# Four graph layers in one kernel: every engine's order of work within a step rearranged

## The diff under test

No operation is added or taken away and none changes its engine; waits move with their operations. In each kind of step the order of the calls in the engines' programs is changed. Loops over k are written out. The core of the diff, TensorE first:

```diff
                 def gat_step(g):                      # TensorE
-                    if exists(n):
-                        bias_values(n)
                     if not begun:
                         broadcast_scores(g, 3)
                     if exists(n):
+                        bias_values(n)
+                    if exists(n):
                         transpose_th(n)
                     start_half(g, 0)
+                    sum_head(g, 0)
                     broadcast_scores(g, 4)
-                    sum_head(g, 0)
                     if exists(n):
                         scores(n)
                         gate_part(n, 0, 0)
-                    sum_head(g, 1)
                     if exists(n):
                         gate_part(n, 0, 1)
-                    sum_head(g, 2)
                     if exists(n):
                         gate_part(n, 0, 2)
+                    sum_head(g, 1)
+                    sum_head(g, 2)
                     broadcast_scores(g, 5)
...
                     broadcast_scores(g, 8)
+                    broadcast_scores(g, 9)
                     sum_head(g, 6)
-                    broadcast_scores(g, 9)
                     sum_head(g, 7)
...
                     sum_head(g, 9)
+                    if exists(n):
+                        broadcast_scores(n, 1)
                     if project_ahead:
                         values_part(ahead, 1, 2)
                     elif queries_ahead:
                         project_q(ahead, (2,))
-                    if exists(n):
-                        broadcast_scores(n, 1)
                 def att_step(g):                      # TensorE
                     project_q(n, (0,))
+                    project_q(n, (1,))
                     if finish:
                         transpose_probs(g, 0)
-                    project_q(n, (1,))
...
                     project_k(n, (1,))
+                    project_k(n, (2,))
                     attend(g, 0)
-                    project_k(n, (2,))
                     transpose_probs(g, 2)
+                    transpose_probs(g, 3)
                     attend(g, 1)
-                    transpose_probs(g, 3)
...
                     project_v(n, 1, 0)
-                    if finish:
-                        project_out(b, 0, 1)
+                    attend(g, 2)
                     project_v(n, 1, 1)
-                    attend(g, 2)
                     transpose_probs(g, 4)
                     attend(g, 3)
                     transpose_probs(g, 5)
                     project_v(n, 1, 2)
+                    if finish:
+                        project_out(b, 0, 1)
...
-                    attend(g, 4)
                     if finish:
                         project_out(b, 1, 2)
+                    attend(g, 4)
                     attend(g, 5)
                 def att_to_gat(g):                    # TensorE, its second half
                     score_pair(g, 2)
+                    pe.wait_ge(y_ready.sem, y_ready.at(b))
+                    transpose_th(n)
                     attend(g, 2)
                     attend(g, 3)
+                    transpose_probs(g, 4)
                     gate_part(n, 0, 0)
+                    transpose_probs(g, 5)
+                    scores(n)
                     gate_part(n, 0, 1)
                     gate_part(n, 0, 2)
-                    pe.wait_ge(y_ready.sem, y_ready.at(b))
-                    transpose_th(n)
-                    transpose_probs(g, 4)
-                    transpose_probs(g, 5)
-                    scores(n)
-                    gate_part(n, 1, 0)
                     attend(g, 4)
                     relative_scores(n)
+                    gate_part(n, 1, 0)
...
                 def gat_step(g):                      # ScalarE
+                    if not exists(n):
+                        exp_end(0)
                     if is_gat(b):
                         exp_z(b)
                     if exists(n):
+                        gate_scale(g)
+                    else:
+                        exp_end(1)
+                    if exists(n):
                         exp_gd(n)
-                    if not exists(n):
-                        exp_end(0)
                     if exists(b) and is_att(b):
                         normalise_apply(b)
                     elif is_gat(b) and is_gat(older):
                         normalise_apply(older)
-                    if exists(n):
-                        gate_scale(g)
-                    else:
-                        exp_end(1)
...
                 def gat_step(g):                      # VectorE
                     if exists(n):
                         max_targets(n)
-                    if done:
-                        add_eps(done)
-                    weights(g, 4)
                     if exists(n):
                         split_sd(n)
                         place_max(n)
                     if done:
+                        add_eps(done)
+                    weights(g, 4)
+                    weights(g, 5)
+                    if done:
                         normalise_shift(done)
-                    weights(g, 5)
                     if is_gat(b):
                         elu(b)
                 def att_step(g):                      # VectorE
-                    keep_probsT_lo(g, 0)
                     if is_gat(b):
                         invert_sums(b)
-                    keep_probsT_lo(g, 1)
                     if is_att(b):
                         normalise_shift(b.prev())
+                    keep_probsT_lo(g, 0)
+                    keep_probsT_lo(g, 1)
                     keep_q_lo(n)
...
                     max_scores(n, 0)
-                    max_scores(n, 1)
                     if is_att(b):
                         add_residual(b)
+                    max_scores(n, 1)
                 def att_to_gat(g):                    # VectorE
+                    keep_probsT_lo(g, 0)
                     normalise_shift(b.prev())
-                    keep_probsT_lo(g, 0)
...
+                    normalise_shift(b)
                     keep_probsT_lo(g, 4)
                     keep_probsT_lo(g, 5)
-                    normalise_shift(b)
+                    split_sd(n)
                     max_targets(n)
                     place_max(n)
-                    split_sd(n)
                 def end_step(g):                      # VectorE
                     weigh_half(g, 0)
+                    invert_half(0)
+                    divide_half(0)
                     weights(g, 6)
                     weights(g, 7)
                     elu(b)
-                    invert_half(0)
-                    weights(g, 8)
-                    divide_half(0)
-                    weights(g, 9)
+                    elu_half(0)
                     normalise_rows(older)
                     add_eps(older)
-                    elu_half(0)
+                    weights(g, 8)
+                    weights(g, 9)
...
                     stats_half(0)
-                    normalise_shift(b)
...
                     nc.vector.tensor_tensor(half_of(end_y, 1), half_of(end_z, 1), half_of(kept_heads, 1), ALU.add)\
                         .then_inc(end_y_ready[1], 1)
+                    normalise_shift(b)
```

More of the change, by code:

```diff
@@ L703, in values @@
                     for t in range(NT):
-                        for k in range(KC):
-                            values_part(g, t, k)
+                        values_part(g, t, 0)
+                        values_part(g, t, 1)
+                        values_part(g, t, 2)
                 def transpose_th(g):
@@ L1058, in first @@
                         pe.wait_ge(lo_ready.sem, lo_ready.at(g.next()))
-                        for k in range(KC):
-                            values_part(g.next(), 0, k)
+                        values_part(g.next(), 0, 0)
+                        values_part(g.next(), 0, 1)
+                        values_part(g.next(), 0, 2)
                         broadcast_scores(g, 2)
@@ L1063, in first @@
                         pe.wait_ge(pick_copied[1], 1)
-                        for k in range(KC):
-                            values_part(g.next(), 1, k)
+                        values_part(g.next(), 1, 0)
+                        values_part(g.next(), 1, 1)
+                        values_part(g.next(), 1, 2)
                     gat_step(g)
@@ L1094, in gat_to_att @@
                         elif h in (4, 5):
-                            for k in range(KC):
-                                project_v(n, h - 4, k)
+                            project_v(n, h - 4, 0)
+                            project_v(n, h - 4, 1)
+                            project_v(n, h - 4, 2)
                         elif h == 6:
@@ L1104, in att_to_gat @@
                     n, b, ahead = g.next(), g.prev(), g.next().next()
+                    pe.wait_ge(v_ready.sem, v_ready.at(g))
+                    values_part(n, 0, 0)
                     transpose_probs(g, 0)
```

(155 more changed lines are left out.)

33 lines of the change are left out of this document (7 added, 26 removed).

## The computation

```python
# x: (32, 256, 384) float32, adj: (32, 256, 256) bool
h = einsum('bnd,ade->bane', x, W); th = tanh(h)                       # GAT
attn = einsum('bane,aeo->bano', th, w_src) + swapaxes(einsum('bane,aeo->bano', th, w_dst), 2, 3)
attn = softmax(where(~adj, -999, where(attn >= 0, attn, 0.2 * attn)))
out = elu(concat_heads(attn @ h + b)); gate = sigmoid(x @ H_w.T + H_b)
gat = gate * out + (1 - gate) * x
...
p = softmax(q @ k.T / sqrt(64) + where(adj, 0, -9e15))                # attention
att = concat_heads(p @ v) @ Wf + bf
...
x = layernorm(x + layer(x))                                           # four times
```

## Where the time went without the edit

| | |
|---|---|
| time, median of 3 runs (lowest to highest) | 355.92 us (354.79 to 358.5) |
| profiled execution, its own time | 356.47 us |
| its span on the slowest core (7) | 354.9 us, the others 351.3 to 353.3 |
| TensorE matmuls busy | 302.7 us (85%) |
| VectorE busy | 275.0 us (77%) |
| ScalarE busy | 208.6 us (59%) |
| GpSimd busy | 198.2 us (56%) |
| chain that ended last, by engine | PE 56%, DVE 20%, ACT 8%, issue 8%, POOL 4%, DMA 3% |

### One profiled run, no edit

The page is one execution under the profiler, slowest core; times in us unless marked ns, Lnnn a source line. Parts: engine busy times, 40 slices in busy tenths (PEclk is TensorE's granted clock), DMA queues, the critical chain, the costliest instruction groups (busy, mean ns, idle before and its releaser), DMA issues.

```text
span 354.9 us, 8475 instructions; the slowest of 8 cores (351.3 to 354.9 us)
## 1 busy us (share of the span) xinstructions
PE 302.7 (85%) x3350; PEld 232.4 (65%) x3350; DVE 275.0 (77%) x610; ACT 208.6 (59%) x357; POOL 198.2 (56%) x159
## 2 busy tenths in 40 slices
PE   5688989988978889989887898899999999998620
PEld 5456777777757567776565566677777778786410
DVE  0854778996886797777966555688898989899995
ACT  2456687682637767867476464567656565664322
POOL 4537687799711650220202304659877685959981
PEclk9899999999999999999999899999999999999855
DMA  7327400040000000000000300000000000001012
GB/s 172 102 72 227 151 3 4 1 136 2 2 1 2 1 2 2 3 2 0 2 2 4 134 0 3 2 1 2 3 3 4 1 3 3 3 4 46 0 39 94
DMA packets 9846, 10.96 MB, mean 31 GB/s; under 512 B 3242, under 2 KB 9680, under 8 KB 9808
## 3 DMA queue, kind: packets, MB, share of 16 engines
q1 hardware_dynamic: 8704, 8.87, 8.3%
q10 hardware_dynamic: 1104, 1.57, 1.5%
HBM read 8.71 MB, written 1.57 MB: 29 GB/s over the span
## 4 chain that ended last, share of the span: by engine, by line
PE 56%; DVE 20%; ACT 8%; issue 8%; POOL 4%; DMA 3%; POOLq 0%; DVEq 0%; SPq 0%; ACTq 0%
PE ps_h L747 7%; PE ps_o L789 6%; PE ps_b L762 6%; PE ps_h L873 5%; PE ps_t L258 5%; PE ps_o L779 4%; PE ps_t L723 4%; DVE buf_a L1571 3%; PE ps_h L250 3%; PE ps_h L252 3%; PE ps_h L251 3%; DVE probsT L1695 3%; DMA x<-in_x 2%; PE ps_b L933 2%; PE ps_o L949 1%
## 5 line engine op out<-in xcount | busy, mean ns | idle before, releaser
L1571 DVE SCALAR_TENSOR_TENSOR buf_a<-ps_b,maskT 128x512 f16<-128x512 f32 x144 | 95.4, 681 | 20.7 <-PE ps_b L762 19.4
L789 PE MATMUL ps_o<-buf_b,buf_a 128*128 128x66 f16 x1152 | 57.0, 194 | 4.9 <-DVE buf_a L1571 4.8
L789 PEld LDWEIGHTS ps_o<-buf_b,buf_a 128*128 128x128 f16 x1152 | 51.7, 98 | 11.1 <-DVE buf_a L1571 5.9
L762 PE MATMUL ps_b<-s_parts,pick 128*128 128x256 f16 x288 | 55.2, 276 | 4.1 <-DVE buf_a L1571 2.5
L289 POOL TENSOR_TENSOR rstd<-var_eps,minus_half 128x2 f32<-128x2 f32 x15 | 10.9, 728 | 65.8 <-DVE var_eps L283 65.5
L2018 POOL TENSOR_TENSOR h_sb<-h_sb,D 128x768 f32<-128x768 f32 x12 | 19.5, 1622 | 35.5 <-ACT b_node L1267 35.5
L527 POOL TENSOR_TENSOR w_lo<-w_stage,w_hi 128x384 f16<-128x384 f32 x24 | 24.8, 1064 | 20.9 <-ACT w_stage L518 20.9
L250 PE MATMUL ps_h<-w_hi,x_hi 128*128 128x384 f16 x96 | 31.3, 327 | 4.0 <-DVE w_lo L486 1.8
L762 PEld LDWEIGHTS ps_b<-s_parts,pick 128*128 128x128 f16 x288 | 24.7, 98 | 14.6 <-DVE buf_a L1571 4.1
L252 PE MATMUL ps_h<-w_hi,x_lo 128*128 128x384 f16 x96 | 31.3, 326 | 0.0
L251 PE MATMUL ps_h<-w_lo,x_hi 128*128 128x384 f16 x96 | 31.3, 326 | 0.0
(11 more groups left out here) (165 smaller groups left out, 825.7 us busy)
## 6 DMA issues: line engine op xcount, KB each, us to landing
out_x<-x SPq DMA_DIRECT2D x8, 192.0 KB, 1.9
x<-in_x SPq DMA_DIRECT2D x3, 384.0 KB, 7.1
w_stage<-in_L_gnn_W SPq DMA_DIRECT2D x2, 576.0 KB, 5.2
w_stage<-in_L_gnn_H_w SPq DMA_DIRECT2D x2, 576.0 KB, 6.1
w_stage<-in_L_gnn_W ACTq DMA_DIRECT2D x3, 192.0 KB, 6.2
w_stage<-in_L_gnn_H_w ACTq DMA_DIRECT2D x1, 576.0 KB, 9.4
w_stage<-in_L_gnn_Wq SPq DMA_DIRECT2D x1, 576.0 KB, 4.4
w_stage<-in_L_gnn_Wk SPq DMA_DIRECT2D x1, 576.0 KB, 9.0
```

The lines of the kernel that those rows point to most:

```text
L762: last = nc.tensor.matmul(ps_b[:, h % 2, m * N:(m + 1) * N], pick[:, g.p, h, m * P:(m + 1) * P], s_parts[:, g.p, :], start=True, stop=True)
L789: last = nc.tensor.matmul(sums[:, t, h % HALF].rearrange("p r e -> p (r e)"), w_att[:, h % NW, m, t * P:(t + 1) * P], vals[g.p][:, r, m, h ...
L1571: nc.vector.scalar_tensor_tensor(w_att[:, h % NW], ps_b[:, h % 2, :].rearrange("p (m n) -> p m n", m=NT), 0.0, maskT[:, g.s], op0=ALU.is_l ...
```

## Expected

TensorE sets the pace in the GAT layers, so gains come only from its gaps in attention and at layer changes. Gains 1.3 + 1.4 + 1.0 + 0.5 + 1.0 = 5.2; 355.9 - 5.2 + 0.9 = 351.6 us, range 346 to 357.5.

## Measured

The edit saved 3.4% of the run time.

The changed kernel takes 344.85 us (median of 4 runs, 344.42 to 345.26) against 357.21 us (4 runs, 354.79 to 359.4) for the kernel before beside it: ratio 0.9655, 95% interval 0.9582 to 0.9729, some 12.4 us faster. The forecast was 351.6, range 346 to 357.5: right in direction, outside its range, and about a third of the gain. One run each of two kernels further down (381.31 us with TensorE's order alone, 373.38 of the kernel before) was in a slower state with a low clock on one die; the medians count them, the ratios do not.

What follows compares the result with a forecast made beforehand.

Steps and rivals of the forecast that it cites:

- 1.5 us at the passage: From attention to GAT: 1.0 us from scores going ahead of two gate parts, perhaps 0.5 from the head remainder.
- 34.12 of 40 us between 180 and 220: TensorE's busy time where layers change, read as not full; gains could only come out of such gaps.
- The scores ahead of the gate parts: From attention to GAT: scores ahead of two of three gate parts, about 1.0 us earlier, before a DMA on the chain.
- the remainder: From attention to GAT: the head remainder goes ahead of the maxima, giving perhaps 0.5 us.
- Attention steps: Chain of shift, q remainder, k chunks, kT: 1.3 us from the earlier shift, 1.4 from the third k chunk.
- The shift ahead of the two probsT remainders: Attention steps: VectorE's shift done while it waits for those remainders, 0.65 us in each of two steps, 1.3.
- the third k chunk ahead of attend(0): Attention steps: the chunk no longer stands behind attend(0), 0.48 us each, 1.4 in three steps.
- VectorE can do it while it waits for them: Attention steps: the shift fits into VectorE's wait for the two probsT remainders, 0.65 us in each of two steps.
- Layer 0: No term of its own; the forecast's GAT steps, some ten, were put near nothing, 0 to 0.3 us each either way.
- GAT steps: Some ten steps where TensorE sets the pace: near nothing, 0 to 0.3 us each either way.
- End: End of the kernel: the shift of 1.15 us on the chain moves behind the last half's gating and sum, up to 1.0.
- The allowance of 0.9 given back: Loss of 0.9 us for probs transposes a q chunk later and broadcasts following each other without head sums between.

## Afterwards

### Why the prediction was wrong

Here a lead is how much earlier than the kernel before a changed kernel reaches the same operation, counted from the first weighing of head sums, on the cores whose clock does not fall on the way.

**The main cause, which it did not see: the first step of layer 2.** Of the 12.4 us, 5.6 come from the passage from attention to layer 2 (put in alone: 351.3 us against 357.0), and 4.1 of them from the first step of layer 2 alone (352.8). The prediction allowed for 1.5 us at the passage, all in the step before, and put the first step of layer 2 at nothing without giving a reason. The busy time that it read, 34.12 of 40 us between 180 and 220, covers both steps, and it asked only of one which operations lie in the gaps. In the first step of layer 2 TensorE had value and output projections behind sums that waited for their values (1.05 us on the slowest core), while VectorE waited 2.4 and 1.6 us for broadcasts; the change puts the projections into those waits. In all, the stretch with the same 620 or so matmuls went from 72 us to 66.

**What carries it is two engines together.** TensorE's new order alone brought 0.6 us. With two exchanges on ScalarE, the transposed tanh ahead of two weight operations of 1.15 us and the high part of x ahead of the gate's tanh, it brought 5.1, against 5.6 for all engines' new order, a difference within the intervals (the leads are 1.2, 4.4 and 5.4). Without the exchanges TensorE came 2.5 us early to the middle of the step and then stood still for 1.5 us before the scores and for 2.5 before a broadcast that hung on the transposed x. On three of eight cores it then ran some 4 us at a granted clock of 0.57, which cost them another 1.7 us. The copy of the transposed tanh started at 210.84 with its input there at 208.95, behind the two weight operations. The Trainium skill says of the queues of ScalarE, VectorE and GpSimd that they are strictly first in, first out (PSUM — Partial Sum Buffer, "Engine vs sequencer instructions"); this trace agrees.

**The scores ahead of the gate parts, forecast 1.0 and 0.5 with the remainder:** measured 1.2 together by the leads, 1.5 by the medians (351.3 us with the whole passage, 352.8 with its second step alone). The mechanism was right and the size near: in the four profiled kernels with the old order TensorE waited for the copy of the scores on every core, 0.65 to 2.6 us; in the two with every engine's new order there, on none.

**Attention steps, forecast 2.7: measured 2.0, but not where it was put.** The shift ahead of the two probsT remainders and the third k chunk ahead of attend(0) were to bring 0.65 and 0.48 in each of the later steps. With this part put in alone the lead grows by 0.5 us between the divisors of graph 0 and those of graph 3. The step that failed is "VectorE can do it while it waits for them". The chain after, in the third attention step (start, us, what), and the two engines there:

```profile
145.21 0.93 DVE stats L266 x2
...
146.70 0.71 POOL rstd L289
147.41 0.02 issue
147.44 0.86 DVE shift L295
148.29 1.21 DVE probsT L1708 x2
```

```profile
147.37 2.65 POOL L527 TENSOR_TENSOR w_lo<-w_stage,w_hi 128x384 f16<-128x384 f32 x3
147.44 0.86 DVE L295 SCALAR_TENSOR_TENSOR shift<-mean_var,rstd 128x2 f32<-128x2 f32 x1 [0.81 <-POOL rstd L289]
```

Put first, the shift makes VectorE stand still for 0.81 us until GpSimd's power has come. Then it lasts 0.86 us itself, as it did in its old place, and both remainders stand behind it. Elsewhere the same instruction takes 0.15; here it ends as the first of GpSimd's three operations ends. This is read from the trace; the shift's move was not tried alone.

What was not forecast is 1.4 us in the first attention step, where ScalarE's first softmax had stood behind a normalisation that was waiting (its exponentials start at 101.06 instead of 105.78). With the new order of the attention steps and of the last step of layer 0 put in alone the kernel took 353.8 us, 3.1 less.

**Layer 0, forecast near nothing:** measured 2.4 us before attention begins. The last step of layer 0, which the forecast leaves out, brings 1.5 of it, the GAT steps' own order 0.9.

**GAT steps, forecast near nothing:** near right for the two last layers, where the lead grows by 0.4 us from the second graph of layer 2 on, since TensorE was and is full.

**End, forecast 1.0:** measured 1.3 between the last weighing of a first half and the end of the span. The size was near, the operation was not the one named: the shift of 1.15 on the chain belonged to the graph two steps before and stood ahead of the last weighing; now it stands behind it and its piece is 0.35 us:

```profile
331.86 0.58 DVE buf_e L1599
...
333.30 0.35 DVE shift L295
```

**The allowance of 0.9 given back** for crowded broadcasts and later transposes has no counterpart: none of the three parts that make up the change (the passage; the way into attention and the attention steps; the rest), put in alone on all engines, loses more than 0.1 us between two marks.

**The range** ended at 346, 5.6 under the sum; one gap that is not read is worth as much.

What stays open: which of TensorE's moves in the first step of layer 2 counts how much, which of the two exchanges, and why the clock falls on some cores and not on others that run the same code. None was tried.

### What to carry to other kernels

Where a new order leaves the busy time as it is, add up the idle time of the leading engine for each kind of step, ask what fills each gap, and do it for every step with gaps, not for the one with the longest wait. An engine's order can be worth little alone, here 0.6 of 5.6 us: look in the partner's fixed queue for what now comes early and stands behind something unrelated. And where a short operation has a long piece on the chain (a shift of 0.15 us with 0.65), find what makes it long before moving it; moved forward, it can take that along and hold what follows. Last, read the same marks on all cores: the slowest core is often the one whose clock fell, and a fall looks like a loss by the change.

### What the runs showed of the hardware

With TensorE's order alone at the passage, TensorE's granted clock on the slowest core fell to 0.57 between 222 and 226 us, after it had been busy for 3.69 of the 5 us from 215 and for 0.82 of the 2 us from 220, and was back at 1.00 in the stretch behind; matmuls came at 0.32 us instead of 0.16. Three of the eight cores fell there, with the same two gaps of 1.5 and 2.5 us as the five that did not; with the two exchanges on ScalarE, which shorten the gaps to 0 and 1.1 us, none of eight did. So a mismatch can cost more than its waits, here 1.7 us more. The Trainium skill advises that matmuls be executed back to back in batches, since the engine scales its power by its use (Perfetto Trace Analysis, "Matmul Optimizations"); the three cores agree with it, and the other five show that such gaps do not always bring a fall.

The clock falls on single cores elsewhere too. Of the kernel before, core 3 fell to 0.50 between 108 and 110 us and core 7 between 196 and 198, while the six others stayed at 1.00 from 28 to 320 us.

On the slowest core, before and after, VectorE's shift (two numbers for each of 128 rows) took 0.14 to 0.16 us where no GpSimd operation was running as it started. In nine other places one was, and there the shift took 0.43 to 1.76 us and ended some 0.02 us after the end of that operation: at 152.80 for 0.86 us with one of GpSimd's from 151.84 for 1.81.

The cores reach the first mark at 35.4 to 42.4 us, though the code up to it is the same or nearly so. Without subtracting that, the slowest core of the kernel with the passage alone (41.83 against 38.13) would seem to lose 3.7 us in a layer that the change doesn't touch.
